# First loads of a decoder block: x in two contiguous halves, the first Q weight and the identity issued by ScalarE, the first K weight in halves, biases later

**Profile.** The page is one execution under the profiler, slowest core; times in us unless marked ns, Lnnn a source line. Parts: engine busy times, 40 slices in busy tenths (PEclk is TensorE's granted clock), DMA queues, the critical chain, the costliest instruction groups (busy, mean ns, idle before and its releaser), DMA issues.

```text
span 241.7 us, 4273 instructions; the slowest of 8 cores (237.6 to 241.7 us)
## 1 busy us (share of the span) xinstructions
PE 224.8 (93%) x1647; PEld 205.4 (85%) x1650; DVE 149.7 (62%) x312; ACT 143.3 (59%) x268; POOL 71.8 (30%) x37
## 2 busy tenths in 40 slices
PE   6699899999999999999999999999999897899680
PEld 2389889999999999999999999999996797787350
DVE  0157974859586685858467484846663736248844
ACT  2358856758576675858667685856776430374310
POOL 0001523061716346170420303032130019034600
PEclk9679999999999999999999999999999999799996
DMA  5999999687979879997884738585572061000001
GB/s 105 281 311 343 336 323 296 194 247 203 283 219 235 262 253 267 309 303 224 274 275 158 261 115 247 186 231 188 171 241 62 0 194 69 1 3 0 0 1 43
DMA packets 14612, 46.62 MB, mean 193 GB/s; under 512 B 1792, under 2 KB 3456, under 8 KB 14464
## 3 DMA queue, kind: packets, MB, share of 16 engines
q1 hardware_dynamic: 14592, 46.35, 63.0%
HBM read 46.08 MB, written 0.26 MB: 192 GB/s over the span
## 4 chain that ended last, share of the span: by engine, by line
PE 78%; DVE 7%; issue 5%; DMA 3%; POOL 2%; ACT 2%; SPq 1%; POOLq 0%; DVEq 0%; ACTq 0%
PE bank L790 61%; PE bank L798 8%; DMA raw<-w_stream 3%; PE bank L966 3%; PE bank L874 3%; DVE w_lo L559 2%; PE bank L847 1%; ACT w_hi L408 1%; POOL cols_lo L373 1%; DVE small L681 1%; DVE small L716 1%; PE bank L998 1%; POOL raw L398 1%; PE bank L911 1%; DVE small L639 1%
## 5 line engine op out<-in xcount | busy, mean ns | idle before, releaser
L790 PE MATMUL bank<-w_hi,xt 128*128 128x256 f32 (+1 forms) x416 | 81.6, 287 | 0.1
L373 POOL TENSOR_TENSOR w_lo<-raw,w_hi 128x1024 fp32r<-128x1024 f32 x16 | 39.2, 2448 | 126.5 <-ACT w_hi L408 126.5
L559 DVE TENSOR_TENSOR w_lo<-raw,w_hi 128x1024 fp32r<-128x1024 f32 (+1 forms) x54 | 64.9, 1227 | 14.1 <-ACT w_hi L408 12.6
L408 ACT CAST w_hi<-raw 128x1024 fp32r<-128x1024 f32 (+1 forms) x70 | 71.3, 1043 | 1.4 <-DMA raw<-w_stream 1.3
L790 PEld LDWEIGHTS bank<-w_hi,xt 128*128 128x128 f32 x416 | 66.4, 189 | 0.7 <-DVE w_lo L559 0.2
L790 PE MATMUL bank<-w_lo,xt 128*128 128x256 f32 (+1 forms) x208 | 58.8, 283 | 0.0
L790 PE MATMUL bank<-xt,w_hi 128*128 128x256 f32 x248 | 46.5, 285 | 0.0
L790 PEld LDWEIGHTS bank<-xt,w_hi 128*128 128x128 f32 x248 | 39.0, 189 | 1.5 <-issue 0.2
L790 PEld LDWEIGHTS bank<-w_lo,xt 128*128 128x128 f32 x208 | 39.2, 188 | 0.2
L790 PE MATMUL bank<-xt,w_lo 128*128 128x256 f32 x124 | 34.7, 280 | 0.0
L586 DVE TENSOR_TENSOR at<-bank,at 128x256 fp32r<-128x256 f32 x15 | 6.4, 424 | 35.9 <-ACT at L435 35.9
(11 more groups left out here) (122 smaller groups left out, 281.9 us busy)
## 6 DMA issues: line engine op xcount, KB each, us to landing
raw<-w_stream SPq DMA_DIRECT2D x70, 512.0 KB, 5.8
raw<-ctx_cols SPq DMA_DIRECT2D x6, 512.0 KB, 7.5
raw<-ctx_rows SPq DMA_DIRECT2D x6, 512.0 KB, 4.3
rows<-ffn_rows SPq DMA_DIRECT2D x1, 1152.0 KB, 10.2
x_f<-x_cols SPq DMA_DIRECT2D x2, 256.0 KB, 5.4
raw<-w_stream SPq DMA_DIRECT2D x2, 256.0 KB, 5.4
x_own<-x_rows SPq DMA_DIRECT2D x1, 256.0 KB, 10.0
raw<-ctx_rows SPq DMA_DIRECT2D x1, 256.0 KB, 3.9
```

The source lines that it names most:

```text
L373: pool.tensor_tensor(lo, raw_of(k)[:, split_cols(k)], hi.bitcast(F32), ALU.subtract).then_inc(lo_done["pool"], 1)
L408: nc.scalar.copy(parts(k)[0], raw_of(k)[:, split_cols(k)]).then_inc(hi_done["act"], 1)
L559: nc.vector.tensor_tensor(lo, raw_of(k)[:, split_cols(k)], hi.bitcast(F32), ALU.subtract).then_inc(lo_done["dve"], 1)
L790: ins = nc.tensor.matmul(out_, lhs(a, st), rhs(b, st), start=start and k == 0, stop=stop and k == n - 1)
```

**Starting point.**

| what | value |
|---|---|
| time, median of 3 runs | 243.42 us (243.07 to 243.6) |
| span of the profiled execution, slowest core | 241.7 us (cores 237.6 to 241.7) |
| PE busy | 224.8 us (93%) |
| DVE, ACT, POOL busy | 149.7, 143.3, 71.8 us |
| read from HBM | 46.08 MB, mean 192 GB/s |
| PE in the first four of 40 slices | 6, 6, 9, 9 tenths |
| granted PE clock in the first four slices | 0.9, 0.6, 0.7, 0.9 |
| DMA share in the first six slices | 5, 9, 9, 9, 9, 9 tenths |
| chain that ended last | PE 78%, DVE 7%, issue 5%, DMA 3%, the rest 7% |

**Reference program.**

```python
# x: (4, 256, 512), ctx: (4, 1601, 512), all float32
q = (x @ wq).reshape(B, S, 32, 192)[..., :128]      # 32 heads, 128 wide
k = (x @ wkv[:, :4096]).reshape(B, S, 32, 128)
v = (x @ wkv[:, 4096:8192]).reshape(B, S, 32, 128)
probs = softmax(where(causal, q @ k.T * 192 ** -0.5, -1e30))
x = layernorm(x + (probs @ v) @ wo)
Q, K = x @ Wq.T + bq, ctx @ Wk.T + bk               # cross attention
x = layernorm(x + softmax(Q @ K.T * 512 ** -0.5) @ ctx)
x = layernorm(x + quantised_swiglu_ffn(x))
```

**Patch.** The transposed x (128x1024, four chunks of 256 columns) was loaded as 128 columns of every chunk, own rows first, then the other rows. Now it is loaded as chunks 0 and 1, then chunks 2 and 3, each a contiguous 512-column half, and its high and low parts are made per half. The first Q weight (two halves) and the identity are issued from ACT's queue at the start of the program. SP issues x, then the first K weight in halves; the exact K of head 0 waits for the first half alone. Two zero matmuls are put between the halves of the first Q, and two behind it. The mask keeps its place with a semaphore of its own, and the two bias vectors move from before the Q weight of pair 1 to before the output weight of pair 8.

```diff
@@ -335,25 +337,23 @@
         @block.sync
         def _(sp):
 
-            x_dram = x_cols.rearrange("p (c t) -> p c t", c=DC)
-            sp.dma_start(x_f4[:, :, P:S], x_dram[:, :, P:S]).then_inc(own_cols_in, 16)
             half = PIECE // 2
-            sp.dma_start(raw_of(ORDER[0])[:, 0:half], source(ORDER[0])[:, 0:half]).then_inc(first_q_in, 16)
-            sp.dma_start(raw_of(ORDER[0])[:, half:PIECE], source(ORDER[0])[:, half:PIECE]).then_inc(landed[0], 16)
-            sp.dma_start(x_f4[:, :, 0:P], x_dram[:, :, 0:P]).then_inc(other_cols_in, 16)
+            k_raw, k_dram = raw_of(("k", 0)), source(("k", 0))
+            sp.dma_start(x_f[:, 0:half], x_cols[:, 0:half]).then_inc(x_front_in, 16)
+            sp.dma_start(x_f[:, half:PIECE], x_cols[:, half:PIECE]).then_inc(x_back_in, 16)
+            sp.dma_start(k_raw[:, 0:half], k_dram[:, 0:half]).then_inc(first_k_in, 16)
+            sp.dma_start(k_raw[:, half:PIECE], k_dram[:, half:PIECE]).then_inc(landed[INDEX[("k", 0)]], 16)
             for n, k in enumerate(ORDER):
-                if n == 0:
+                if n <= INDEX[("k", 0)]:
                     continue
-                if n == INDEX[("v", 0)]:
-                    sp.dma_start(ident[:, :], ident_in).then_inc(ident_set, 16)
                 if n == INDEX[("q", 1)]:
-                    sp.dma_start(mask[:, :], mask_in).then_inc(consts_in, 16)
-                    sp.dma_start(bq, xa_bq).then_inc(consts_in, 16)
-                    sp.dma_start(bk, xa_bk).then_inc(consts_in, 16)
+                    sp.dma_start(mask[:, :], mask_in).then_inc(mask_here, 16)
                 if n == INDEX[("o", 0)]:
                     sp.dma_start(x_own[:, :], x_rows).then_inc(own_in, 16)
                 if n == INDEX[("o", PAIRS // 2)]:
                     sp.dma_start(rows[:, :], ffn_rows).then_inc(ffn_rows_in, 16)
+                    sp.dma_start(bq, xa_bq).then_inc(consts_in, 16)
+                    sp.dma_start(bk, xa_bk).then_inc(consts_in, 16)
                 if n >= RAW:
 
                     sp.wait_ge(*raw_free(ORDER[n - RAW]))
@@ -439,11 +439,17 @@
                 nc.scalar.copy(at[:, 0, h * P:(h + 1) * P], last_pv_bank[h][:, 0:P]).then_inc(at_hi, 1)
 
 
+            half = PIECE // 2
+            q_raw, q_dram = raw_of(("q", 0)), source(("q", 0))
+            act.dma_start(q_raw[:, 0:half], q_dram[:, 0:half]).then_inc(first_q_in, 16)
+            act.dma_start(q_raw[:, half:PIECE], q_dram[:, half:PIECE]).then_inc(landed[INDEX[("q", 0)]], 16)
+            act.dma_start(ident[:, :], ident_in).then_inc(ident_set, 16)
             act.wait_ge(warm_set, 1)
             nc.scalar.activation(warm[:, 1:2], warm[:, 0:1], ACT.Exp)
-            act.wait_ge(own_cols_in, 16)
-            act.wait_ge(other_cols_in, 16)
-            nc.scalar.copy(xt[:, 0, :], x_f[:, :]).then_inc(x_hi, 1)
+            act.wait_ge(x_front_in, 16)
+            nc.scalar.copy(xt[:, 0, 0:half], x_f[:, 0:half]).then_inc(x_hi, 1)
+            act.wait_ge(x_back_in, 16)
+            nc.scalar.copy(xt[:, 0, half:PIECE], x_f[:, half:PIECE]).then_inc(x_hi, 1)
             high(("k", 0))
             q_copy(0)
             high(("v", 0))
@@ -487,7 +493,7 @@
                 nc.scalar.copy(x1t[:, 2 * j:2 * j + 2, :].rearrange("p c t -> p (c t)"), x1t_bank[j][:, 0:S])\
                     .then_inc(x1t_out, 1)
             high(("rows", 5))
-            act.wait_ge(consts_in, 48)
+            act.wait_ge(consts_in, 32)
             for c in range(DC):
                 act.wait_ge(xq_mm, c + 1)
                 nc.scalar.activation(qt[:, c, :], q_bank[c][:, 0:P], ACT.Identity, bias=bq[:, c:c + 1])\
@@ -592,11 +598,14 @@
             nc.vector.memset(neg_magic, -MAGIC)
             nc.vector.memset(magic, MAGIC).then_inc(magic_set, 1)
             nc.vector.memset(xs[:, CTX:KEYS], 0.0).then_inc(pad_set, 1)
-            dve.wait_ge(x_hi, 1)
-            nc.vector.tensor_tensor(xt[:, 1, :], x_f[:, :], xt[:, 0, :].bitcast(F32), ALU.subtract).then_inc(x_lo, 1)
+            half = PIECE // 2
+            for j, cols in enumerate((slice(0, half), slice(half, PIECE))):
+                dve.wait_ge(x_hi, j + 1)
+                nc.vector.tensor_tensor(xt[:, 1, cols], x_f[:, cols], xt[:, 0, cols].bitcast(F32),
+                                        ALU.subtract).then_inc(x_lo, 1)
             low(("k", 0))
             low(("v", 0))
-            dve.wait_ge(consts_in, 48)
+            dve.wait_ge(mask_here, 16)
             for p in range(PAIRS):
                 mine = [k for k in BY_TURN[p + 1] if low_engine(k) == "dve"]
                 if p > 1:
@@ -809,13 +818,18 @@
 
                 if p == 0:
                     w = raw_of(("q", 0))
-                    pe.wait_ge(own_cols_in, 16)
                     for c in range(DC):
-                        if c % 2 == 0:
-                            pe.wait_ge(*((first_q_in, 16) if c == 0 else landing(("q", 0))))
+                        if c == 0:
+                            pe.wait_ge(x_front_in, 16)
+                            pe.wait_ge(first_q_in, 16)
+                        if c == 2:
+                            keep_clock(2)
+                            pe.wait_ge(x_back_in, 16)
+                            pe.wait_ge(*landing(("q", 0)))
                         ins = nc.tensor.matmul(v_bank[:, 0:S], x_f4[:, c, P:2 * P], w[:, c * S:(c + 1) * S],
                                                start=c == 0, stop=c == DC - 1)
                     ins.then_inc(q_mm, 1)
+                    keep_clock(2)
                 else:
                     slot = w_slot(("q", p))
                     pe.wait_ge(*low_count(("q", p)))
@@ -831,15 +845,14 @@
                     pe.wait_ge(qk_lo, 2 * (p - 1) + h + 1)
                 if p == 0 and h == 0:
 
-                    pe.wait_ge(*landing(("k", 0)))
-                    pe.wait_ge(other_cols_in, 16)
+                    pe.wait_ge(first_k_in, 16)
                     w = raw_of(("k", 0))
                     exact(qk_bank[0][:, P:3 * P], lambda c: w[:, c * P:(c + 1) * P], lambda c: x_f4[:, c, :], range(DC))
                     pe.wait_ge(ident_set, 16)
                 else:
                     pe.wait_ge(*low_count(("k", p)))
                     if p == 0:
-                        pe.wait_ge(x_lo, 1)
+                        pe.wait_ge(x_lo, 2)
                     three(qk_bank[h][:, P:3 * P], lambda a, c: w_parts[a][:, slot, h * D + c * P:h * D + (c + 1) * P],
                           lambda b, c: xt4[:, b, c, :], range(DC))
                 if h == 0:
```

More of the change, by code:

```diff
@@ L197, in build @@
         consts_in = sem("consts_in")
-        own_cols_in = sem("own_cols_in")
-        other_cols_in = sem("other_cols_in")
+        mask_here = sem("mask_here")
+        x_front_in = sem("x_front_in")
+        x_back_in = sem("x_back_in")
         first_q_in = sem("first_q_in")
+        first_k_in = sem("first_k_in")
         ident_set = sem("ident_in")
```

**Estimate beforehand.** TensorE, nearly always busy from about 20 us, was taken as the bound, so only the head could pay, as far as weights keep up. Of a 1.0 to 1.7 us lead, 1.4 off 243.42 gave 242.0 us, range 240.9 to 243.3.

**Outcome.** Faster: a run takes 0.55% less time than it did.

| kernel | median | ratio to before, 95% interval |
|---|---|---|
| before | 243.69 us (20 runs) | |
| changed | 242.48 us (20 runs) | 0.9945 [0.9926, 0.9964] |

The account below looks back on a forecast made before the run.

Parts of the forecast that it names:

- What bounds the kernel, and that a lead stays to the end: From about 20 us TensorE is nearly always busy; a head saving reaches the end only if the weights keep up.
- K should so start near 9.3 us: In the head: exact K starts near 9.3 us instead of 11.22, from half a weight, closed idle transfer time, packets and biases.
- 2 to 3 us at the end of the exact K: In the head: the earlier start and the held clock together make the exact K end 2 to 3 us sooner.
- The forecast's own terms: Exact K in the head: 0.9 us half weight, 0.5 idle transfers, perhaps 0.5 packets and biases; clock 0 to 1.7 more.
- The clock: In the head: filler matmuls may hold the granted clock up for part of the 3.78 us exact K, 0 to 1.7 us.
- The lead is cut to what the whole stream has gained, 1.0 to 1.7 us: From 20 to 30 us, with transfers saturated, only the weight stream's own gain of 1.0 to 1.7 us remains.
- The terms of that gain: Weight stream in the head: idle transfer time closed, 0.5 us; larger x packets and moved biases, perhaps 0.5 us together.
- the 1.4 us: Whole kernel: the saving taken off 243.42 us, with the remaining lead put at 1.0 to 1.7 us.
- the first term: In the head: ACT issues Q beside SP's x, so idle transfer time partly closes, 0.5 us.
- The prediction's rival: In the head: shared engines, K's first half no earlier, fillers ahead, saturated stream takes the rest; 243.6 us; slower 0.06, within 0.2% 0.18.

**Why the prediction was right in its time, and which of its steps were not.**

The time went from 243.69 to 242.48 us, a ratio of 0.9945 (1.3 us). Its main cause: the weight stream runs ahead of where it ran before, because the first loads are issued sooner and two loads of a few bytes a row are gone from among them. By 15 us a core has moved 3.62 MB instead of 3.20, worth 1.27 us at the stream's 338 GB/s, and the mean span of all cores was 238.88 us against 240.11 (the two measured at different times). In eight kernels (before, changed, and six with parts of the change undone, done alone or tripled) the mean span followed those bytes, from +0.50 us at 3.04 MB to -1.1 to -1.5 us at 3.5 to 3.65 MB. The bytes are those of one execution of each.

Two marks are used below. ACT copies the Q rows once in each of the kernel's 16 turns: the fourth copy lies near 43 us, the sixteenth near 171. The exact K is the K projection of the first head, which multiplies the raw float32 weight.

- **What bounds the kernel, and that a lead stays to the end: right.** Between the fourth and the sixteenth copy of the Q rows every core of every kernel took 128.2 or 128.3 us. The lead that a core has at 43 us it keeps to 171; behind that the cores differ by up to 3.6 us in the kernel before and 2.9 in the changed one, with the same mean to 0.2 us.
- **"K should so start near 9.3 us": wrong.** The median over the cores went from 10.87 to 11.66 us. The prediction took 0.9 us for half a K weight, and the half did land 1.1 us before the whole weight had (9.74 against 10.82). But this was counted as if K waited for its weight alone. Q stands ahead of K on TensorE, and the second half of the first Q started later, at 9.10 us instead of 8.48, because the second half of its weight landed later (8.57 instead of 7.96) and on five cores the first two fillers (the zero matmuls that the change adds) were still ahead of it; the other two fillers followed it, 1.06 us on the profiled core. With the fillers left out K started at 10.82 us. Q now needs all of x there, where it needed the own columns alone, but that is not shown to be the reason: with x by own columns again it started at 9.87 us. Whether loading K in halves brings anything was not tried by itself.
- **"2 to 3 us at the end of the exact K": wrong.** The median end was 13.64 us before and 13.61 after. The later start ate what the clock gave back. The forecast's own terms, 1.9 us at the start and 0 to 1.7 more, would have been 1.9 to 3.6 us.
- **The clock: the mechanism was right, its worth was nil.** The exact K took 1.9 to 2.4 us on all eight cores, where it had taken 3.7 to 3.8 on four cores and 2.0 to 2.7 on the other four; the forecast had 3.78 for all. But with the four fillers left out, K took 3.62 us again on the profiled core at a granted clock of 0.50 (1.2 GHz), it ended earlier in the median of the cores (13.18 us), and the ratio was 0.9935 [0.9905, 0.9965], no worse than 0.9945 with them.
- **"The lead is cut to what the whole stream has gained, 1.0 to 1.7 us": right, and this step carried the time.** The median landings of the K weight of pair 1 and of the Q weights of pairs 2 and 3 are 1.0 to 1.1 us earlier (17.38 to 16.35, 22.58 to 21.61, 29.53 to 28.46 us), and the fourth copy of the Q rows 0.9 us.
- **The terms of that gain: the sizes were near, the 1.4 us in part a lucky choice.** The prediction gave 0.5 us to closed idle transfer time and perhaps 0.5 us to larger x packets and later biases together. That is 1.0 us; the 1.4 that it took off was chosen from 1.0 to 1.7 and not added up. The mean busy share of the transfer engines in the first 7 us rose from 0.585 to 0.654, which is the 0.5 us of the first term. Later biases alone shortened the mean span by 0.52 us, and biases loaded three times lengthened it by 0.50, which makes 0.34 us a pair over the three. For 4 KB (two vectors of 128 rows of 16 bytes) that is far from their bytes, which would be 0.01 us at 338 GB/s. Their 256 packets of 9 ns take 0.14 us of the 16 engines, and their two issues kept SP from issuing weights for 1.4 us (core 2 before); the second seems the larger part of the price, but no run took them apart. The Trainium skill, page "DMA: Bandwidth & Descriptors", section Specifications, asks for transfers of at least 512 bytes for line rate. The trace agrees for the biases (16 bytes in 9 ns against 4 KB in 159), and has packets of 512 bytes, at 27 ns, still slower by the byte than those of 4 KB.
- **The sooner start of the transfers has two ways, and they do not add: with the rest of the change in place either was enough.** Q on ACT's queue alone gave 0.49 us. With all of the change but Q back on SP the ratio was 0.9944 [0.9913, 0.9976], and with all of it but x by 512-byte rows 0.9924 [0.9896, 0.9951]. Contiguous halves of x make SP quicker (an issue of 0.38 instead of 0.66 us), and a second issuer starts beside it. The same page of the Trainium skill, section "Issuing engines are not separate DMA queues", says that a second issuer saves only the issuing time, since all run on the same 16 DMA engines. The unchanged ratio with Q back on SP agrees. Contiguous halves were not tried alone on the kernel before, so larger packets (an estimated 0.4 us less of the engines' time for x, from 27 ns for a packet of 512 bytes and 84 ns for one of 2 KB in the trace), shorter issues, K in halves and the order of the first loads are not separated.

The prediction's rival was that K's first half lands no earlier, the fillers stand ahead of K and the saturated stream takes the rest. One part of it came true: the fillers stood ahead and K started no earlier. K's first half did land earlier, and the stream did not take the rest, because the stream itself had moved.

The intervals of the ratios for late biases alone (0.9984), biases three times (1.0019) and Q on ACT's queue alone (0.9979) each include 1; that these parts matter rests on the mean spans and on the bytes, and on their agreement over eight kernels, not on any one ratio.

**What to carry to other kernels.**

When a stream of weights saturates the transfers through the head of a kernel, the start of the compute in that head is worth little; what counts is how many bytes have moved by the time TensorE next has to wait for weights (from 20 to 30 us here). Get the first transfers issued soon, by short issues or by a second issuer, and keep loads of a few bytes a row out of the saturated stretch: issuing one of 2 KB took SP 0.66 us, as long as a weight of 512 KB (1.94 us for three). Look for a stretch that takes the same time on every core and in every variant, and read a small change at its start and over many cores, not from the span of one execution.

**What the runs showed of the hardware that was not expected.**

Cores that run the same program differ by more than the change. The changed kernel's profiled execution, by cores:

```profile
core 0: 237.5 us, clock 0.992
core 1: 239.1 us, clock 0.991
...
core 6: 242.1 us, clock 0.977
```

Part of it is made in the stall at 25 to 30 us. On core 6 ACT waited 1.93 us for one weight, TensorE stood for 2.03 us, and then its clock fell; the timeline rows of ACT and TensorE and the windows:

```profile
25.66 1.05 ACT L408 CAST w_hi<-raw 128x1024 fp32r<-128x1024 f32 x1 [1.93 <-DMA raw<-w_stream]
...
29.04 1.68 PE L807 MATMUL bank<-pt,v 128*128 128x128 f32 x8 [2.03 <-ACT pt L431]
```

```profile
25.00:30.00 5.00, 2.97 (x24) 2.81 (x23) 4.28 (x5) 4.34 (x7) 0.09 (x1) 0.95 0.99 346
30.00:35.00 5.00, 5.00 (x26) 4.44 (x25) 2.38 (x10) 2.92 (x8) 2.28 (x1) 0.71 1.01 344
```

That core made its fourth Q copy at 45.45 us, against the median 42.33. The other part is made behind the sixteenth copy of the Q rows, where the cores of the kernel before took 66.0 to 69.6 us. Core 2 had the 69.6 and core 7 took 66.2; from 205 to 210 us the clock of the one was down and of the other not:

```profile
205.00:210.00 5.00, 3.82 (x13) 3.46 (x14) 1.39 (x3) 1.71 (x5) 0.34 (x1) 0.66 0.01 2
```

```profile
205.00:210.00 5.00, 5.00 (x28) 4.30 (x27) 2.47 (x9) 2.14 (x7) 1.12 (x1) 1.00 0.00 0
```

TensorE of core 2 had worked 4.21 of the 5 us before that drop, that of core 7 4.82. Which core is struck changes from execution to execution, and since the metric is the slowest of eight, this hides half a microsecond in a head.

In the head the granted clock of a window is no safe reading by itself. On core 6 of the kernel before it reads 1.00 from 11 to 13 us, and yet the exact K took 3.71 us there, as long as at 0.50 on core 2 (3.78); on core 3 it took 1.99:

```profile
10.42 3.71 PE L798 MATMUL bank<-x_f,raw 128*128 128x256 f32 x8 [0.70 <-DMA raw<-w_stream]
```

```profile
11.00:13.00 2.00, 2.00 (x6) 1.63 (x5) 0.75 (x2) 0.57 (x3) 0.00 (x0) 1.00 0.94 273
```

Where the two disagree, the length of the matmuls is the safer reading.
